# Both first layers of a pair of units, then both second layers, in a routed feed-forward kernel

**Profiler page.** The page is one execution under the profiler, slowest core; times in us unless marked ns, Lnnn a source line. Parts: engine busy times, 40 slices in busy tenths (PEclk is TensorE's granted clock), DMA queues, the critical chain, the costliest instruction groups (busy, mean ns, idle before and its releaser), DMA issues.

```text
span 393.0 us, 8949 instructions
## 1 busy us (share of the span) xinstructions
PE 307.7 (78%) x2109; PEld 264.9 (67%) x2117; DVE 257.9 (66%) x1117; ACT 209.0 (53%) x670; POOL 223.9 (57%) x249
## 2 busy tenths in 40 slices
PE   7296987898875952220399999999999999999990
PEld 4164765776764842110288888988888888999990
DVE  4225979798797598669326666666666666666661
ACT  4245486665565440000166666666667767765550
POOL 5710320247765748877677305777777777744341
PEclk9759689879888568555559999999999999999997
DMA  7951203072111111111122101111211211110100
GB/s 210 309 133 33 75 0 108 2 191 80 39 47 37 36 36 46 50 58 51 44 61 59 31 3 38 56 53 60 59 51 58 60 54 51 57 42 28 36 29 20
DMA packets 26710, 24.46 MB, mean 62 GB/s; under 512 B 3987, under 2 KB 23587, under 8 KB 26662
## 3 DMA queue, kind: packets, MB, share of 16 engines
q0 software_dynamic: 6144, 13.32, 10.9%
q1 hardware_dynamic: 20518, 10.58, 10.1%
HBM read 15.14 MB, written 8.75 MB: 61 GB/s over the span
## 4 chain that ended last, share of the span: by engine, by line
PE 54%; POOL 20%; DVE 10%; issue 9%; DMA 2%; ACT 2%; POOLq 0%; DVEq 0%; ACTq 0%
PE at_ps L1263 22%; PE wh_ps L1244 18%; POOL sorted_rows L354 13%; PE at_ps L1261 5%; POOL rstd L363 4%; PE wh_ps L1125 2%; PE q_ps L1232 2%; DVE rows L634 2%; DVE bn L654 1%; DVE bn L662 1%; ACT wh L435 1%; POOL rows L384 1%; DVE lrelu L607 1%; PE q_ps L1113 1%; PE q_ps L1152 1%
## 5 line engine op out<-in xcount | busy, mean ns | idle before, releaser
L1263 PE MATMUL at_ps<-experts,hid 128*128 x620 | 106.8, 295 | 0.0
L1244 PE MATMUL wh_ps<-unit_x,unit_w 128*128 128x128 f32 x620 | 97.2, 281 | 0.5 <-DVE unit_x L1045 0.5
L541 ACT ACTIVATE hid<-wh_ps,unit_w 128x128 f32<-128x128 f32 x310 | 89.8, 369 | 14.1 <-PE wh_ps L1244 13.9
L390 POOL DMA_INDIRECT out_x<-rows x64 | 62.3, 973 | 53.4 <-DVE rows L1054 41.4
L1263 PEld LDWEIGHTS at_ps<-experts,hid 128*128 128x128 f32 x620 | 82.6, 194 | 4.0
L1244 PEld LDWEIGHTS wh_ps<-unit_x,unit_w 128*128 128x128 f32 x620 | 84.0, 197 | 1.0 <-DVE unit_x L1045 0.9
L354 POOL DMA_INDIRECT sorted_rows<-rows,pos x64 | 64.7, 1011 | 34.8 <-DVE pos L801 17.4
L1054 DVE SCALAR_TENSOR_TENSOR rows<-at_ps,rows 128x128 f32 x155 | 54.5, 351 | 45.6 <-PE at_ps L1263 25.6
L384 POOL DMA_INDIRECT rows<-sorted_rows,row_of x64 | 61.3, 957 | 20.8 <-issue 17.1
L1045 DVE COPY unit_x<-xnT 128x128 f32 x155 | 38.0, 245 | 25.4 <-issue 21.5
L1036 DVE COPY unit_w<-experts 128x258 f32 x155 | 46.9, 305 | 2.5 <-issue 2.5
(11 more groups left out here) (190 smaller groups left out, 426.3 us busy)
## 6 DMA issues: line engine op xcount, KB each, us to landing
xnT<-in_x SPq DMA_DIRECT2D x8, 512.0 KB, 4.4
adj_sb<-in_adj SPq DMA_DIRECT2D x8, 512.0 KB, 5.1
experts<-in_L_ffn_W SPq DMA_DIRECT2D x1, 1024.0 KB, 6.6
experts<-in_L_ffn_W SPq DMA_DIRECT2D x2, 512.0 KB, 8.1
sorted_rows<-rows,pos POOLq DMA_INDIRECT x64, 2.4
rows<-sorted_rows,row_of POOLq DMA_INDIRECT x64, 2.5
out_x<-rows POOLq DMA_INDIRECT x64
w_raw<-in_L_gnn_W SPq DMA_DIRECT2D x1, 64.0 KB, 3.2
```

The costliest lines, as they stand in the source:

```text
L390: nc.gpsimd.indirect_dma_start(out=out_v, out_offset=bass.IndirectOffsetOnAxis(ap=rows[:, q + 1, TOK:TOK + 1].bitcast(I32), axis=0), in_=r ...
L541: last = nc.scalar.activation(hid[:, n % HR, c, :], wh_ps[:, n % 3, c * P:(c + 1) * P], ACT.Gelu, bias=unit_w[:, n % WR, B1 + c:B1 + c + 1])
L1244: last = nc.tensor.matmul(wh_ps[:, n % 3, c * P:(c + 1) * P], unit_w[:, n % WR, c * P:(c + 1) * P], unit_x[:, n % XS, :], start=True, stop ...
L1263: last = nc.tensor.matmul(at_ps[:, n % 3, 0:P], hid[:, n % HR, c, :], experts[:, bass.ds(e, 1), W2C + c * P:W2C + (c + 1) * P], start=Fals ...
```

**Timings so far.**

| what | value |
|---|---|
| time, median of 3 runs | 392.62 us (391.54 to 393.58) |
| the profiled execution: its time, its span | 394.76 us, 393.0 us |
| TensorE matmul: busy, share of the span | 307.7 us, 78% |
| VectorE, ScalarE, GpSimd: busy | 257.9, 209.0, 223.9 us |
| busy time from 300 to 350 us: TensorE, VectorE, ScalarE | 49.48, 32.48, 34.70 us of 50 |
| busy time from 350 to 375 us: TensorE, VectorE, ScalarE | 25.00, 17.01, 14.45 us of 25 |
| idle time before the bias product's weight load (L1261), all 155 | 13.2 us, 12.7 of it with no releaser seen |
| granted TensorE clock from 250 to 375 us | 1.00 |

**Reference program.**

```python
x = x + gnn(layernorm(x), adj, W, a)
xf = layernorm(x)                                  # 8192 rows of 128
top2_vals, top2_idx = top_k(softmax(xf @ gate_w + gate_b), 2)
cw = zeros(8192, 8); cw[row, top2_idx] += top2_vals
for w1, b1, w2, b2, we in experts:                 # w1 128x256, w2 256x128
    out += we[:, None] * (gelu(xf @ w1 + b1) @ w2 + b2)
x = x + out
```

**Modification.** TensorE's order in a pair becomes: the transpose, the first layers of both units of the next pair, the load of a word, the second layers of both units of this pair. A pair of units shares one of three PSUM banks in `wh_ps` and in `at_ps`. GELU waits for both first layers of its pair, a weighted sum for both second layers. ScalarE does the copy of a transpose and the normalising after the odd unit of a pair, where it did them after the even one. VectorE makes all four copies of a pair, loads the word, and does both sums. A tile's offset is taken from the word by a mask and a multiplication, without shifting it down to a number first; rows of `rows` lie 144 elements apart in place of 139.

```diff
-        def tile_in(word, k):
-            return within((word >> (10 if k == 0 else 3)) & (TF - 1), NT)
+        def tile_times(word, k, size):
+            if k == 0:
+                return within((word & ((TF - 1) * FIELD)) // 64 * (size * 64 // FIELD), NT * size)
+            return within((word & ((TF - 1) * E)) * (size // E), NT * size)
+        def of_unit(ps, n, width):
+            return ps[:, n // 2 % 3, n % 2 * width:(n % 2 + 1) * width]
+        def pair_end(n):
+            return min(n // 2 * 2 + 2, NU)
...
             def gelu(n):
-                act.wait_ge(up_done, n + 1)
+                act.wait_ge(up_done, pair_end(n))
...
                 gelu(n)
-                if n % 2 == 0:
+                if n % 2 == 1:
                     if n // 2 + 3 < NT:
                         copy_xnT(n // 2 + 3)
...
             def combine(n, word):
-                tile = tile_in(word, n % 2)
+                at = tile_times(word, n % 2, ROW_STEP)
                 e = expert_in(word, n % 2)
-                dve.wait_ge(down_done, n + 1)
+                dve.wait_ge(down_done, pair_end(n))
...
-                if n + AHEAD < NU:
-                    copy_weights(n + AHEAD, expert_in(words[j + AHEAD // 2], 0))
-                if n + XA < NU:
-                    copy_x(n + XA, words[j + XA // 2])
-                combine(n, words[j])
-                if n + 1 + AHEAD < NU:
-                    copy_weights(n + 1 + AHEAD, expert_in(words[j + AHEAD // 2], 1))
+                for k in range(2):
+                    if n + k + AHEAD < NU:
+                        copy_weights(n + k + AHEAD, expert_in(words[j + AHEAD // 2], k))
+                    if n + k + XA < NU:
+                        copy_x(n + k + XA, words[j + XA // 2])
                 if n + 2 + AHEAD < NU:
                     words.append(load_word(j + 1 + AHEAD // 2))
-                if n + 1 + XA < NU:
-                    copy_x(n + 1 + XA, words[j + XA // 2])
-                if n + 1 < NU:
-                    combine(n + 1, words[j])
+                for k in range(2):
+                    if n + k < NU:
+                        combine(n + k, words[j])
...
             def up(n):
                 pe.wait_ge(unit_ready, unit_copies(n))
-                if n >= 3:
-                    pe.wait_ge(hid_ready, n - 2)
+                if n >= 6:
+                    pe.wait_ge(hid_ready, pair_end(n - 6))
...
-                if n >= 3:
-                    pe.wait_ge(o_added, n - 2)
+                if n >= 6:
+                    pe.wait_ge(o_added, pair_end(n - 6))
...
-                if n + 2 < NU:
-                    up(n + 2)
-                down(n, words[j])
-                if n + 3 < NU:
-                    up(n + 3)
+                for k in range(2, 4):
+                    if n + k < NU:
+                        up(n + k)
                 if n + 4 < NU:
                     words.append(load_word(j + 2))
-                if n + 1 < NU:
-                    down(n + 1, words[j])
+                for k in range(2):
+                    if n + k < NU:
+                        down(n + k, words[j])
```

More of the change, by code:

```diff
@@ L29 @@
 ROW = TOK + 1
+ROW_STEP = 144
 B1 = HC * P
@@ L138, in build @@
         rowinv = sb("rowinv", [P, GB])
-        rows = sb("rows", [P, N_GRAPHS + 1, ROW])
+        rows = sb("rows", [P, N_GRAPHS + 1, ROW_STEP])
         logits = sb("logits", [P, N_GRAPHS, E])
@@ L355, in sort_rows @@
                         out=sorted_rows, out_offset=bass.IndirectOffsetOnAxis(ap=pos[:, t:t + 1], axis=0),
-                        in_=rows[:, t + 1, :], in_offset=None).then_inc(rows_sorted, 16)
+                        in_=rows[:, t + 1, 0:ROW], in_offset=None).then_inc(rows_sorted, 16)
             def rstd_of(i):
@@ L384, in load_tile @@
                 nc.gpsimd.indirect_dma_start(
-                    out=rows[:, q + 1, :].bitcast(I32), out_offset=None, in_=sorted_rows.bitcast(I32),
+                    out=rows[:, q + 1, 0:ROW].bitcast(I32), out_offset=None, in_=sorted_rows.bitcast(I32),
                     in_offset=bass.IndirectOffsetOnAxis(ap=row_of[:, q:q + 1], axis=0)).then_inc(tile_loaded[q % XR], 16)
@@ L540, in gelu @@
                 for c in range(HC):
-                    last = nc.scalar.activation(hid[:, n % HR, c, :], wh_ps[:, n % 3, c * P:(c + 1) * P], ACT.Gelu,
+                    last = nc.scalar.activation(hid[:, n % HR, c, :], of_unit(wh_ps, n, HC * P)[:, c * P:(c + 1) * P], ACT.Gelu,
                                                 bias=unit_w[:, n % WR, B1 + c:B1 + c + 1])
@@ L1034, in _ @@
             rows_flat = rows[:, :, :].rearrange("n t w -> n (t w)")
+            xnT_flat = xnT[:, :, :].rearrange("n t w -> n (t w)")
             def copy_weights(n, e):
@@ L1042, in copy_x @@
             def copy_x(n, word):
-                tile = tile_in(word, n % 2)
+                at = tile_times(word, n % 2, P)
                 dve.wait_ge(xnT_ready, min(n // 2 + 1, NT))
-                nc.vector.tensor_copy(unit_x[:, n % XS, :], xnT[:, bass.ds(tile, 1), :]).then_inc(unit_ready, 1)
+                nc.vector.tensor_copy(unit_x[:, n % XS, :], xnT_flat[:, bass.ds(at, P)]).then_inc(unit_ready, 1)
             def combine(n, word):
-                tile = tile_in(word, n % 2)
+                at = tile_times(word, n % 2, ROW_STEP)
                 e = expert_in(word, n % 2)
-                dve.wait_ge(down_done, n + 1)
+                dve.wait_ge(down_done, pair_end(n))
                 if n >= 1:
                     dve.wait_ge(o_added, n)
-                o = rows[:, bass.ds(tile, 1), 0:P].rearrange("n o d -> n (o d)")
-                nc.vector.scalar_tensor_tensor(out=o, in0=at_ps[:, n % 3, 0:P], scalar=rows_flat[:, bass.ds(tile * ROW + e + CW, 1)],
+                o = rows_flat[:, bass.ds(at, P)]
+                nc.vector.scalar_tensor_tensor(out=o, in0=of_unit(at_ps, n, P), scalar=rows_flat[:, bass.ds(at + e + CW, 1)],
                                                in1=o, op0=ALU.mult, op1=ALU.add).then_inc(o_added, 1)
@@ L1240, in up @@
                 pe.wait_ge(unit_ready, unit_copies(n))
-                if n >= 3:
-                    pe.wait_ge(hid_ready, n - 2)
+                if n >= 6:
+                    pe.wait_ge(hid_ready, pair_end(n - 6))
                 for c in range(HC):
-                    last = nc.tensor.matmul(wh_ps[:, n % 3, c * P:(c + 1) * P], unit_w[:, n % WR, c * P:(c + 1) * P],
+                    last = nc.tensor.matmul(of_unit(wh_ps, n, HC * P)[:, c * P:(c + 1) * P], unit_w[:, n % WR, c * P:(c + 1) * P],
                                             unit_x[:, n % XS, :], start=True, stop=True)
@@ L1257, in down @@
                     pe.wait_ge(experts_loaded, 48)
-                if n >= 3:
-                    pe.wait_ge(o_added, n - 2)
+                if n >= 6:
+                    pe.wait_ge(o_added, pair_end(n - 6))
                 b2_rows = experts_bf[0:65, bass.ds(e, 1), 2 * B2C + 1:2 * WCOLS:2]
-                nc.tensor.matmul(at_ps[:, n % 3, 0:P], ones_bf[0:65, 0:P], b2_rows, start=True, stop=False)
+                nc.tensor.matmul(of_unit(at_ps, n, P), ones_bf[0:65, 0:P], b2_rows, start=True, stop=False)
                 for c in range(HC):
-                    last = nc.tensor.matmul(at_ps[:, n % 3, 0:P], hid[:, n % HR, c, :],
+                    last = nc.tensor.matmul(of_unit(at_ps, n, P), hid[:, n % HR, c, :],
                                             experts[:, bass.ds(e, 1), W2C + c * P:W2C + (c + 1) * P],
```

**Forecast.** TensorE was taken to bound the stage of units. Closing its gap gave 61 x 0.16 = 9.8 us, less about 1 us for a slower start and end: 392.6 - 9 = 383.6 us, between 380.5 and 390.

**Effect.** The kernel now needs 2.1% more time.

The changed kernel takes 402.02 us (median of 4 runs, 398.47 to 402.90), beside 393.10 us for the kernel before in the same comparison. The ratio is 1.0207, with a 95% interval from 1.0151 to 1.0262: the kernel got slower, though the interval lies on both sides of 2%. The profiled execution took 402.86 us, with a span of 401.1 us.

The account below looks back on a forecast made before the run.

Parts of the forecast that it names:

- The gap in front of the odd second layer: TensorE idles before the odd unit's second layer, awaiting its GELU; 0.16 us in each of 61 pairs, 9.8 us, could go.
- TensorE's floor: Stage of units: TensorE's least time for a pair, about 2.24 us with a transpose (2.13 + 0.11), no gain without.
- The step that failed: VectorE in the stage of units: its shorter extraction saves time off TensorE's path, so the sum counts nothing for it.
- The rival that came true: VectorE's late sums, four copies and word cost 2.5 us a pair; 61 pairs lose 0.1 us each; about 399 us; chance 0.08.

**Why the prediction was wrong.**

**The gap in front of the odd second layer: right.** The prediction said that this gap of about 0.2 us was the wait for the odd unit's GELU, held up by ScalarE's copy of the transpose, and that the change would close it. It closed: the idle time there fell from 13.1 to 0.5 us. With ScalarE's new order alone, on the kernel before, the kernel took 381.6 us, 3.5% less.

**TensorE's floor: right in kind, too high.** The prediction put a pair with a transpose at 2.24 us and gave the pairs without one nothing to gain from 2.13 us. With ScalarE's new order alone a pair with a transpose took 2.12 us, 0.28 us less and not 0.16, and with the sums' addresses fixed a pair without one took 2.01 us, as one did with ScalarE's order alone (364.23 to 366.24 us). So the 2.13 us were not TensorE's own pace: a round of VectorE behind the last transpose of the kernel before took 2.13 us as well, with all its idle time on "issue" and none on TensorE.

**The step that failed:** "VectorE's shorter extraction saves time that is off this path." The sum of the prediction puts VectorE's new order at nothing, because VectorE is taken to be off TensorE's path. It did not stay off the path, and the extraction got hardly shorter. The main cause of the measured 402.0 us is that the change puts VectorE's two sums of a pair back to back. The second waits for the first to end, and only then does the sequencer work out its addresses: 179 + 40 ns of register work, in a gap of 0.41 us that was 0.18 or 0.19 us before. With the 0.52 us of the word load and the first sum's register work, VectorE needed 2.41 us for a pair and waited for nobody, while TensorE could have done it in 2.01 to 2.12 us. Four runs show it. VectorE's new order alone, on the kernel before, made it 3.1% slower (408.4 us). The changed kernel with two copies put between the two sums took 381.5 us; with the sums' addresses fixed when the program is built, so that the register work is gone and the sums go to other rows, 375.2 us; with the word load moved away from the sums, still 403.1 us.

**The rival that came true.** The prediction named it, two sums and four copies in 2.5 us for a pair and a kernel at 399 us, but gave "slower" a chance of 0.08 only. VectorE's busy share of 65% in the stage (32.48 of 50 us) looks like room. It was none: in the stretch from 364 to 372 us of the kernel before, six of seven sums waited for no TensorE result but for "issue", 0.18 to 0.19 us each, a stretch in which their register work falls. That the rival's 399 us came near is partly luck. It lets the 61 pairs with a transpose lose 0.1 us each; in the traces 58 of these lost 2.4 us in all, and the 16 pairs without a transpose, which it leaves out, lost 4.2 us, going from 2.13 to 2.40 us near the end.

The Trainium skill says in "Perfetto Trace Analysis", section "Identifying the Most-Contended Engine", that for VectorE the busy share is a measure of contention and a fair one of how near the engine is to its limit. This case differs: in the changed kernel VectorE set the pace at 30.88 of 50 us busy, 62%, since the sequencer's time isn't counted as busy.

What stays open: TensorE's order by pairs and the bank for a pair have not been shown to be worth anything beyond ScalarE's order. With copies between the sums the whole change took 381.5 us, and ScalarE's order alone on the kernel before 381.6 us; the ratios' intervals overlap. In the profiled executions the stage of units itself was shorter with the whole change and copies between, 171.8 against 175.3 us, but that is one execution of each.

**What to carry to other kernels.**

Where an engine computes addresses in registers, its room is not one minus its busy share: look at what its waits end on, and at what its sequencer does meanwhile. Here VectorE's idle time ended on "issue" or on itself, the word load and the register work filled it, and VectorE set the pace at 62% busy. "Issue" alone proves nothing: TensorE's 13.1 us before the bias product's weight load were "issue" too, and moving ScalarE's copy of the transpose showed that they were a wait for ScalarE. When instructions that depend on each other are brought together, the wait and the register work of the second come into the open; with independent copies between them, 0.41 us became 0.18 us. But a copy must not be put behind the wait for a round of the other engine whose next round needs that copy: with VectorE's order of before put back into the changed kernel, such a loop over two engines made it 481.8 us, 22% above the kernel before.

**What was not expected of the hardware.**

The shorter extraction saved little. Per copy of a tile, the sequencer's records were two operations of 45 ns and one of 57 ns before (147 ns). After, they were 40 + 65 = 105 ns for an odd unit's tile, but about 170 ns for an even unit's (45 + 124 to 127 as a rule); per sum they were 179 + 45 ns before and 179 + 40 ns after (medians). Fewer instructions, longer ones: VectorE's program lost 155 instructions, and the register records of its copies and sums add up to 73.6 us before and 73.0 us after. What the odd copies save does count where VectorE sets the pace: with VectorE's new order alone and the old extraction a round took 2.48 us (from the sum of 380.06 us to the one of 382.54 us), with the new one 2.41 us.

Loading one word from on-chip memory into a register held VectorE's sequencer for 304 ns (median of 78). When the load was moved, the idle time moved with it, from 0.52 us in one place to 0.26 and 0.18 us in two.
